# Expert stages with tiles ordered by half of the tokens, rows stored by slot, and W2 read at register addresses

## The chip, the cores and the metric

One core of one Trainium2 chip runs the whole program. The time is device time in microseconds (us) of one execution, the median of several runs; a profile is one more execution of the same program. All data is float32 unless a row says bf16 or f16.

## What is computed

The input x is [4, 512, 128], so there are 2048 tokens of 128 features. A mixture of 8 experts (128 to 512 to 128, with ReLU; each token goes to its best expert alone, weighted by that expert's probability) stands before and behind a block of linear attention and a quantised-GELU feed-forward layer.

```python
def _L0_ffn_ref(x, router_W, router_b, W1, b1, W2, b2):
    logits = jnp.einsum('bsd,de->bse', x, router_W) + router_b
    probs = jax.nn.softmax(logits, axis=-1)
    top1 = jnp.argmax(probs, axis=-1)
    gates = jax.nn.one_hot(top1, 8) * probs
    h = jax.nn.relu(jnp.einsum('bsd,edf->besf', x, W1) + b1[:, None, :])
    y = jnp.einsum('besf,efd->besd', h, W2) + b2[:, None, :]
    return jnp.einsum('bse,besd->bsd', gates, y)

x = x + 0.5 * _L0_ffn_ref(_layernorm(x), ...)
x = x + _L0_attn_ref(_layernorm(x), ...)     # linear attention, then w2(table_gelu(w1(layernorm(x))))
x = x + 0.5 * _L0_ffn_ref(_layernorm(x), ...)
```

## The kernel before

The five engines' programs are written out by hand and meet at semaphores; there is no scheduler, so the order on each engine is the order of the code. The tokens are 16 blocks of 128 (T = 16), 4 blocks to each of the 4 sequences (a "group", NG = 4). The two expert stages, m = 0 and m = 1, run the same code.

**Route.** When the top expert of each token is known (`oh`), PE counts ranks (`ranks`, L655), DVE works out where each token goes in a list that is sorted by expert, each expert's part being filled up to whole tiles of 128 rows. That makes at most NT = 23 tiles. DVE writes the expert of each tile (`eid`), the one-hot tables `inq` and `inr` (L977, L980); POOL (the GpSimd engine) multiplies `inq` by the token number (`inqt`, L434); 16 small matmuls (`sources`, L676) turn the tables into the list of the token that stands in each row. DVE copies that out as `srcu` (rows to gather) and `dstu` (rows to scatter).

**Tiles.** For each tile k: POOL gathers 128 rows of the normalised input from DRAM with an indirect DMA (L424, into one of 8 buffers `Xg`); SP (the engine that only issues DMAs here) reads the tile's expert number into a register (L307: a TENSOR_LOAD of one value, a FUSED_REGOPS and a SEQ_ASSERT that check its bounds) and copies that expert's W1, W2, b1, b2 (578 KB) from `ew` into one of 8 buffers `ewc`, all inside SBUF (L311). PE turns the rows (`turn`, L683), multiplies by W1 (`up`, L690) and by W2 (`down`, L702); ACT takes the first product out with ReLU into `hT` (L491); DVE copies the turned rows (`take_x`, L994) and adds b2 (`take_y`, L999, into `ysb`). PE's order is turn(k+2), up(k+1), down(k).

**Back to tokens.** POOL scatters each tile's 128 rows to DRAM in token order (L430), between the gathers, which run 10 tiles ahead. When all 23 scatters have landed, SP reads the four groups back (L327) into `Yg` (the same memory as `xnT`). A group is then combined, x += gate * Yg: by DVE (L1013) or by POOL (L450, L452). After stage 0 DVE combines groups 0 and 1, POOL groups 2 and 3, each followed by layer-norm statistics (DVE) and a `normaliser` on POOL (L372 to L395); attention on group 0 starts as soon as its rows are normalised, and its numerators (PE L788) follow in DVE's order behind `begin(2)`, the statistics of group 2. After stage 1 DVE combines groups 0, 2, 3 and POOL group 1, and SP stores the output (L334).

**Between.** PE fills known waits with dummy bf16 matmuls (`keep_warm`, L625, 128x512). The attention's own weights are loaded by SP (L297, L299) behind the expert weights and ahead of the first tile's copy.

Of the kernel before, what the change touches and what calls it, by code (L numbers as in the profile page):

```python
# [5 lines left out]
P = 128  # L6
D = 128
B = 4
S = 512
TOK = B * S  # L10
T = TOK // P
# [11 lines left out]
NT = (TOK + NE * (P - 1)) // P  # L23
UNROLL = 8
# [4 lines left out]
POOL_GROUP = 1  # L29
# [6 lines left out]
W1_AT, W2_AT, B1_AT, B2_AT, EW = 0, F, F + FC * D, F + FC * D + FC, F + FC * D + FC + D  # L36
# [6 lines left out]
def macaron_kernel(nc, x_d, g1_d, b1_d, wq_d, wk_d, wv_d, wo_d, g2_d, b2_d, w1_d, w2_d,  # L43
# [10 lines left out]
    y_scr = nc.dram_tensor("y_scratch", [TOK + NT * P, D], f32, kind="Internal").ap()  # L54
    xn_scr_v = xn_scr.rearrange("(t p) d -> p t d", p=P)
    y_scr_v = y_scr[0:TOK, :].rearrange("(t p) d -> p t d", p=P)

    ctx = ExitStack()
    with ctx:
# [3 lines left out]
        def sem(name):  # L63
# [32 lines left out]
        ltE = sb("ltE", [P, NE, NE])  # L96
# [27 lines left out]
        empty = sb("empty", [P, NT])  # L124
        inq = sb("inq", [P, T, NT], f16)
        inqt = sb("inqt", [P, T, NT], f16)
        inr = sb("inr", [P, T, P], f16)
        srcu = sb("srcu", [P, NT], u32)
        dstu = sb("dstu", [P, NT], u32)

        Xg = sb("Xg", [P, UNROLL, D])
        ewc_own = sb("ewc_own", [P, UNROLL - 4, EW])
# [25 lines left out]
        act_flat, qb_flat = actT.rearrange("p s c n -> p (s c n)"), qb.rearrange("p c n -> p (c n)")  # L158
        ewc = ([ewc_own[:, u, :] for u in range(UNROLL - 4)]
               + [act_flat[:, u * EW:(u + 1) * EW] for u in range(3)] + [qb_flat[:, 0:EW]])  # L160
# [31 lines left out]
        inqt_ready = sem("inqt_ready")  # L192
# [3 lines left out]
        dst_ready = sem("dst_ready")  # L196
# [8 lines left out]
        y_scattered = sem("y_scattered")  # L205
        yg_in = [sem(f"yg_in{g}") for g in range(NG)]
# [34 lines left out]
        out_by_pool = sem("out_by_pool")  # L241
# [42 lines left out]
        def _(sp):  # L284
# [5 lines left out]
            sp.dma_start(ew[:, :, B2_AT:EW], eb2_d.unsqueeze(0).broadcast_to([P, NE, D])).then_inc(ew_in, 16)  # L290
            sp.dma_start(ew[:, :, W1_AT:W1_AT + F], ew1_d.rearrange("e p f -> p e f")).then_inc(ew_in, 16)
            for e in range(NE):
                sp.dma_start(ew[:, e, W2_AT:B1_AT].rearrange("p (c d) -> p c d", d=D),  # L293
                             ew2_d[e, :, :].rearrange("(c p) d -> p c d", p=P)).then_inc(ew_in, 16)
# [898 lines left out]
```

## Time and profile before

| | us |
|---|---|
| median of 3 runs | 259.72 (258.79 to 260.72) |
| the profiled execution | 261.39 |
| its span | 259.4 |
| busy PE / POOL / ACT / DVE | 211.6 / 139.3 / 116.2 / 114.9 |
| mean granted TensorE clock | 0.915 of 2.4 GHz |

The profiled execution is 2.0 us longer than its span and 0.6% longer than the median. The span has seven stretches, cut where PE's work changes: the front and first route until 32.6 us, stage 0's tiles until 80.7, the way back to tokens and the first steps of attention until 105.1 (the numerators of group 0), attention and feed-forward until 176.3, the second route until 191.3, stage 1's tiles until 239.3, and the tail. PE is busy 82% of the span, but its dummy matmuls are 40.3 us of that.

### The profile page before, as it was taken

To read this page: it belongs to the slowest core of one execution; us is meant where nothing else is said; L and a number is where in the kernel's file an instruction comes from. 1 tells how busy PE (TensorE), PEld (TensorE's weight loads), DVE (VectorE), ACT (ScalarE), POOL (GpSimd) and SP (SyncE) were. 2 spreads that over 40 slices of the span, in tenths; PEclk is the share of its full clock that TensorE was granted. 3 is DMA by queue.
4 is the path that set the end of the run, shared out by engine and by line. 5 is a ranking of instruction groups with operands and counts; after the bars stand their busy time and mean duration, and the time that the engine had idled before them with its cause. 6 is when DMAs were issued, how large, how long until landed. Compare 5 with 4: busy or idle time off the path is not lost.

```text
span 259.4 us, 4330 instructions
## 1 busy us (share of the span) xinstructions
PE 211.6 (82%) x1464; PEld 168.1 (65%) x1464; DVE 114.9 (44%) x448; ACT 116.2 (45%) x311; POOL 139.3 (54%) x200
## 2 busy tenths in 40 slices
PE   6998499999897687899878999889969999698000
PEld 3843199999894235877743777864459999597000
DVE  3697012222220265666678779658512223122050
ACT  2700036656551026798869736560026565354000
POOL 5813757777777179831224244210377777777430
PEclk9998759999999689599999999999799999999755
DMA  6999799999931500000000001011799999831174
GB/s 183 295 355 262 235 386 395 344 382 375 376 98 51 159 23 3 1 0 3 0 1 0 0 4 40 27 57 40 283 358 384 356 372 371 305 58 53 41 202 121
DMA packets 30726, 45.36 MB, mean 175 GB/s; under 512 B 3728, under 2 KB 22192, under 8 KB 30704
## 3 DMA queue, kind: packets, MB, share of 16 engines
q1 hardware_dynamic: 25648, 38.01, 40.3%
q0 software_dynamic: 2944, 6.04, 8.1%
q10 hardware_dynamic: 2112, 1.05, 1.4%
q8 instruction: 11, 0.18, 0.3%
q14 instruction: 11, 0.09, 0.1%
HBM read 11.69 MB, written 6.16 MB: 69 GB/s over the span
## 4 chain that ended last, share of the span: by engine, by line
PE 47%; DMA 12%; SPq 11%; POOL 10%; DVE 8%; issue 5%; ACT 5%; DVEq 0%; POOLq 0%
PE bank L690 12%; PE bank L702 11%; SPq L293 6%; DMA Xg<-xn_scratch,srcu 6%; POOL y_scratch L430 6%; PE bank L829 6%; PE bank L820 4%; DMA xnT<-y_scratch 3%; POOL Xg L424 2%; PE bank L788 2%; PE bank L683 2%; PE bank L764 2%; DMA y_scratch<-ysb,dstu 2%; DVE x L1013 2%; DMA ewc_own<-ew 1%
## 5 line engine op out<-in xcount | busy, mean ns | idle before, releaser
L424 POOL DMA_INDIRECT Xg<-xn_scratch,srcu x46 | 44.5, 967 | 20.7 <-issue 11.6
L430 POOL DMA_INDIRECT y_scratch<-ysb,dstu x46 | 45.2, 982 | 16.1 <-issue 12.5
L491 ACT ACTIVATE hT<-bank,ewc_own 128x128 f32<-128x128 f32 x96 | 27.4, 368 | 57.3 <-PE bank L690 56.6
L625 PE MATMUL bank<-ones_bf 128*128 128x512 bf16 x139 | 40.3, 443 | 5.8 <-DMA y_scratch<-ysb,dstu 3.2
L372 POOL TENSOR_SCALAR vin<-mv 128x4 f32<-128x4 f32 x16 | 3.6, 224 | 50.8 <-DVE mv L899 50.3
L625 PEld LDWEIGHTS bank<-ones_bf 128*128 128x128 bf16 x139 | 14.6, 113 | 25.1 <-issue 8.1
L690 PE MATMUL bank<-xT,ewc_own 128*128 128x128 f32 x192 | 27.4, 289 | 2.5 <-DMA ewc_own<-ew 2.5
L690 PEld LDWEIGHTS bank<-xT,ewc_own 128*128 128x128 f32 x192 | 24.9, 203 | 2.9 <-DMA ewc_own<-ew 2.9
L491 ACT ACTIVATE hT<-bank,actT 128x128 f32<-128x128 f32 x72 | 20.6, 369 | 13.5 <-PE bank L690 13.5
L702 PE MATMUL bank<-ewc_own,hT 128*128 128x128 f32 x192 | 26.0, 280 | 0.0
L702 PEld LDWEIGHTS bank<-ewc_own,hT 128*128 128x128 f32 x192 | 24.1, 197 | 0.0
L999 DVE TENSOR_TENSOR ysb<-bank,ewc_own 128x128 f32<-128x128 f32 x24 | 7.0, 292 | 35.9 <-PE bank L702 35.9
L994 DVE COPY xT<-bank 128x128 f32<-128x128 f32 x46 | 13.0, 283 | 20.0 <-PE bank L683 20.0
L702 PE MATMUL bank<-actT,hT 128*128 128x128 f32 x144 | 19.2, 276 | 0.7 <-ACT hT L491 0.7
L690 PE MATMUL bank<-xT,actT 128*128 128x128 f32 x144 | 19.0, 275 | 0.0
L683 PE MATMUL bank<-ident,Xg 128*128 128x128 f32 x46 | 13.2, 288 | 6.8 <-DMA Xg<-xn_scratch,srcu 6.8
L702 PEld LDWEIGHTS bank<-actT,hT 128*128 128x128 f32 x144 | 17.5, 192 | 1.1 <-ACT hT L491 1.1
L690 PEld LDWEIGHTS bank<-xT,actT 128*128 128x128 f32 x144 | 17.5, 192 | 0.0
L820 PE MATMUL bank<-h1T,w 128*128 128x512 f32 x32 | 15.3, 608 | 1.4 <-ACT h1T L563 0.9
L999 DVE TENSOR_TENSOR ysb<-bank,actT 128x128 f32<-128x128 f32 x18 | 5.3, 292 | 25.2 <-PE bank L702 25.2
L829 PE MATMUL bank<-w,actT 128*128 128x128 f32 x128 | 15.1, 276 | 0.3 <-ACT actT L571 0.3
L829 PEld LDWEIGHTS bank<-w,actT 128*128 128x128 f32 x128 | 14.6, 192 | 0.3 <-issue 0.3
(146 smaller groups left out, 349.7 us busy)
## 6 DMA issues: line engine op xcount, KB each, us to landing
ewc_own<-ew SPq DMA_DIRECT2D x24, 578.0 KB
actT<-ew SPq DMA_DIRECT2D x18, 578.0 KB, 5.0
qb<-ew SPq DMA_DIRECT2D x4, 578.0 KB
ew<-in_L_ffn_W_dram SPq DMA_DIRECT2D x1, 2048.0 KB, 11.2
ew<-in_L_ffn_W_dram SPq DMA_DIRECT2D x8, 256.0 KB, 7.4
xnT<-y_scratch SPq DMA_DIRECT2D x8, 256.0 KB, 3.7
x<-in_L_attn_x_dram SPq DMA_DIRECT2D x4, 256.0 KB, 3.7
xn_scratch<-xn ACTq DMA_DIRECT2D x4, 256.0 KB, 7.0
```

The source lines that it names most:

```text
L293: sp.dma_start(ew[:, e, W2_AT:B1_AT].rearrange("p (c d) -> p c d", d=D), ew2_d[e, :, :].rearrange("(c p) d -> p c d", p=P)).then_inc(ew_in ...
L424: g.indirect_dma_start(out=Xg[:, k % UNROLL, :], out_offset=None, in_=xn_scr, in_offset=bass.IndirectOffsetOnAxis(ap=srcu[:, k:k + 1], axis=0)
L430: g.indirect_dma_start(out=y_scr, out_offset=bass.IndirectOffsetOnAxis(ap=dstu[:, k:k + 1], axis=0), in_=ysb[:, k, :], in_offset=None).the ...
L491: last = A(hT[:, t.slot, c * P:(c + 1) * P], bank[2 + t.parity][:, c * P:(c + 1) * P], ACT.Relu, bias=ewc[t.ahead][:, B1_AT + c:B1_AT + c ...
L625: mm(bank[2][:, :], ones_bf[:, :], bc(ones_bf[:, :].unsqueeze(1), [P, 4, P]), start=True, stop=True)
L683: nc.tensor.transpose(bank[t.parity][:, 0:P], Xg[:, t.ahead, :], ident[:, :]).then_inc(xg_T, 1)
L690: last = mm(bank[2 + t.parity][:, c * P:(c + 1) * P], ewc[t.ahead][:, c * P:(c + 1) * P], xT[:, t.slot, :], start=True, stop=True)
L702: last = mm(bank[4 + t.parity][:, 0:D], hT[:, t.slot, c * P:(c + 1) * P], ewc[t.ahead][:, W2_AT + c * D:W2_AT + (c + 1) * D], start=c == 0 ...
L820: mm(bank[2 + n % 3][:, :], w1[:, c * P:(c + 1) * P], h1T[:, b % 2, :], start=True, stop=True).then_inc(u_ps, 1)
L829: last = mm(bank[6 + b % 2][:, j * P:(j + 1) * P], actT[:, b % 2, c, j * P:(j + 1) * P], w2[:, c, :], start=c == 0, stop=c == FC - 1)
L994: v.tensor_copy(xT[:, t.slot, :], bank[t.parity][:, 0:P]).then_inc(xT_ready, 1)
L999: v.tensor_tensor(out=ysb[:, t.k, :], in0=bank[4 + t.parity][:, 0:D], in1=ewc[t.ahead][:, B2_AT:EW], op=ALU.add).then_inc(y_ready, 1)
```

## The change

Both expert stages are rebuilt on four points.

1. **Tile order.** The list of rows is sorted first by half of the tokens and then by expert. The 23 tiles stay 23; the first 15 of them (EARLY) are enough for the first 1024 tokens. A tile's number in the list is worked out by three small steps of DVE and PE in turn (`tile_list`), and POOL works `eid` out of it; POOL's `inqt` is gone (the token number goes into `inr`).
2. **Back to tokens.** SP stores each tile's 128 rows as they are to `slot_scratch` (64 KB, L329 of the new file), in its tile loop, and POOL gathers them back by token: 8 indirect DMAs for the first 8 blocks once the first 15 tiles are stored (`bring_early`), 8 more once all are (`bring_late`). The 23 scatters and the four reads are gone.
3. **W2 stays.** Only W1, b1, b2 are copied per tile (128x644, 322 KB); PE reads W2 straight from `ew` at an address that it works out from a register. SP and PE therefore each load all 23 expert numbers into registers with one instruction ahead of their tiles (`load_list`, then 46 bounds-check instructions).
4. **Order around it.** The attention's weights are loaded in SP's tile loop of stage 0 (tiles 8 to 17); DVE combines group 0 and takes its statistics among its last three tiles of stage 0 (`begin_first`); after stage 1 DVE combines all four groups; several `keep_warm` counts change (14 ahead of the first tile become 7, 16 ahead of `sources` become 2, 1, 2 and 8).

The core of the diff:

```diff
-W1_AT, W2_AT, B1_AT, B2_AT, EW = 0, F, F + FC * D, F + FC * D + FC, F + FC * D + FC + D
+W1_AT, B1_AT, B2_AT, W2_AT, EW = 0, F, F + FC, F + FC + D, F + FC + D + FC * D
+CW = W2_AT
+        def load_list(eng, table, most):
+            return nc.values_load_multi_w_load_instructions(table[0:1, 0:NT], [eng.engine], min_val=0, max_val=most)[1]
 # SP
-                def expert(t):
-                    return sp.value_load(eid[0:1, t.k:t.k + 1], min_val=0, max_val=NE - 1)
-                    sp.dma_start(ewc[t.ahead], ew[:, bass.ds(e, 1), :].squeeze(1)).then_inc(ewc_in[t.ahead], 16)
+                    sp.dma_start(ewc[t.ahead], ew[:, bass.ds(e, 1), 0:CW].squeeze(1)).then_inc(ewc_in[t.ahead], 16)
+                def store_slots(k):
+                    sp.dma_start(slot_scr_v[:, k, :], ysb[:, k, :]).then_inc(y_stored[k >= EARLY], 16)
                 sp.wait_ge(eid_ready, m + 1)
+                experts = load_list(sp, eid, NE - 1)
                 for k in range(NT):
-                    e = expert(t)
                     if k >= UNROLL:
                         sp.wait_ge(y_ready, m * NT + 1 + k - UNROLL)
-                    load_weights(t, e)
-                sp.wait_ge(y_scattered, 16 * NT * (m + 1))
-                for g in range(NG):
-                    sp.dma_start(Yg[:, g * GT:(g + 1) * GT, :],
-                                 y_scr_v[:, g * GT:(g + 1) * GT, :]).then_inc(yg_in[g], 16)
+                        store_slots(k - UNROLL)
+                    load_weights(t, experts[k])
+                    if m == 0 and 0 <= k - UNROLL < len(attention_weights):
+                        sp.dma_start(*attention_weights[k - UNROLL]).then_inc(w_in, 16)
+                for k in range(NT - UNROLL, NT):
+                    sp.wait_ge(y_ready, m * NT + 1 + k)
+                    store_slots(k)
 # POOL
-                for k in range(NT):
-                    scatter(k)
-                    if k + AHEAD < NT:
-                        gather(k + AHEAD)
+                for k in range(NT):
+                    gather(k)
+                pool.wait_ge(posu_ready, m + 1)
+            def bring_early(m):
+                pool.wait_ge(y_stored[0], 16 * EARLY * (m + 1))
+                for group in range(HGT):
+                    bring_back(group)
+            def bring_late(m):
+                pool.wait_ge(y_stored[1], 16 * (NT - EARLY) * (m + 1))
+                for group in range(HGT, NG):
+                    bring_back(group)
+            def bring_back(group):
+                here = slot_scr[0:(EARLY if group < HGT else NT) * P, :]
+                for t in range(group * GT, (group + 1) * GT):
+                    g.indirect_dma_start(out=Yg[:, t, :], out_offset=None, in_=here,
+                                         in_offset=bass.IndirectOffsetOnAxis(ap=posu[:, t:t + 1], axis=0)
+                                         ).then_inc(yb_in[group], 16)
 # PE
+            def load_experts(m):
+                pe.wait_ge(eid_ready, m + 1)
+                return load_list(pe, eid, NE - 1)
-                                  ewc[t.ahead][:, W2_AT + c * D:W2_AT + (c + 1) * D], start=c == 0, stop=c == FC - 1)
+                                  ew[:, bass.ds(e[k], 1), W2_AT + c * D:W2_AT + (c + 1) * D].squeeze(1), start=c == 0, stop=c == FC - 1)
             ranks(0)
-            keep_warm(WARM_ROUTE)
+            keep_warm(2)
+            tile_list(0)
+            keep_warm(WARM_ROUTE // 2)
             sources(0)
-            keep_warm(WARM_GATHER)
-            experts(0)
+            e = load_experts(0)
+            keep_warm(WARM_GATHER // 2)
+            pe.wait_ge(w2_in, 16 * NE)
+            experts(0, e)
```

What this does to the order on two engines. First PE, from `sources(0)` to the first `down` of stage 0; before:

```order
L676 MATMUL bank4<-inqt,inr 128x23 [waits inr_ready] x15
L625 MATMUL bank2<-ones_bf 128x512 x14
L683 MATMUL bank0<-ident,Xg 128x128 [waits g_in0]
L683 MATMUL bank1<-ident,Xg 128x128 [waits g_in1]
L690 MATMUL bank2<-xT,ewc_own 128x128 [waits xT_ready,ewc_in0]
L690 MATMUL bank2<-xT,ewc_own 128x128 x3
L683 MATMUL bank0<-ident,Xg 128x128 [waits g_in2]
L690 MATMUL bank3<-xT,ewc_own 128x128 [waits xT_ready,ewc_in1]
L690 MATMUL bank3<-xT,ewc_own 128x128 x3
L702 MATMUL bank4<-ewc_own,hT 128x128 [waits hT_ready]
L702 MATMUL bank4<-ewc_own,hT 128x128 x3
```

and now:

```order
L736 MATMUL bank4<-inq,inr 128x23 [waits inr_ready] x15
L281 TENSOR_LOAD eid [waits eid_ready]
L281 ISA x46
L671 MATMUL bank2<-ones_bf 128x512 x7
L748 MATMUL bank0<-ident,Xg 128x128 [waits g_in0,w2_in]
L748 MATMUL bank1<-ident,Xg 128x128 [waits g_in1]
L755 MATMUL bank2<-xT,ewc_own 128x128 [waits xT_ready,ewc_in0]
L755 MATMUL bank2<-xT,ewc_own 128x128 x3
L748 MATMUL bank0<-ident,Xg 128x128 [waits g_in2]
L755 MATMUL bank3<-xT,ewc_own 128x128 [waits xT_ready,ewc_in1]
L767 ISA [waits hT_ready]
L767 MATMUL bank4<-ew,hT 128x128
```

The register load and its 46 checks stand between `sources` and the dummy matmuls, of which 7 are left behind them and none beside them; in `down`, one register instruction stands ahead of each of the four matmuls.

Second POOL, from the last rows that it moves for stage 0 to the combine of group 2; before (L430 is the scatter, L372 and L395 are the first and last steps of a normaliser):

```order
L424 DMA Xg<-xn_scratch,srcu 128x128 [waits xg_T]
L430 DMA y_scratch<-ysb,dstu 4992x128 [waits y_ready] x10
L372 TENSOR_SCALAR vin<-mv 128x4 [waits stats_ready]
L388 TENSOR_SCALAR vin<-mv 128x4
L389 TENSOR_SCALAR nmean<-mv 128x4
L393 TENSOR_TENSOR rstd<-vin,mhalf 128x4 [waits pool_chain]
L395 TENSOR_TENSOR shift<-rstd,nmean 128x4 [waits pool_chain]
```

and now, the second normaliser and what follows it:

```order
L391 TENSOR_SCALAR vin<-mv 128x4 [waits stats_ready]
L407 TENSOR_SCALAR vin<-mv 128x4
L408 TENSOR_SCALAR nmean<-mv 128x4
L412 TENSOR_TENSOR rstd<-vin,mhalf 128x4 [waits pool_chain]
L414 TENSOR_TENSOR shift<-rstd,nmean 128x4 [waits pool_chain]
L412 TENSOR_TENSOR rstd<-vin,mhalf 128x4
L414 TENSOR_TENSOR shift<-rstd,nmean 128x4 [waits pool_chain]
L485 DMA xnT<-slot_scratch,posu 128x128 [waits y_stored1]
L485 DMA xnT<-slot_scratch,posu 128x128 x7
L493 TENSOR_TENSOR xnT<-xnT,gate 128x512 [waits yb_in2]
L495 TENSOR_TENSOR x<-xnT,x 128x512 [waits pool_chain]
```

Before, the moves end with ten scatters and the two normalisers and the combine follow with nothing between; now eight gathers (of the late half) stand between the normaliser of group 1 and the combine of group 2.

## Rows read from the trace of the kernel before

**Rows 1.** Stretches: us; busy us of PE, PEld, DVE, ACT, POOL; clock, DMA share, GB/s.
```profile
32.60:80.70 48.10, 46.89 (x390) 46.10 (x391) 10.80 (x44) 26.32 (x92) 35.02 (x37) 0.95 0.84 320
80.70:105.10 24.40, 17.13 (x74) 8.30 (x72) 10.28 (x40) 6.60 (x14) 15.44 (x25) 0.81 0.19 56
...
191.30:239.30 48.00, 44.82 (x390) 43.62 (x389) 11.22 (x45) 26.31 (x92) 36.42 (x39) 1.00 0.76 279
...
185.00:187.40 2.40, 2.40 (x7) 0.88 (x6) 0.66 (x4) 0.00 (x0) 1.57 (x2) 0.50 0.62 245
```

**Rows 2.** Timeline of PE in stage 0's tiles: start, us, what, [idle before].
```profile
57.10 1.06 PE L690 MATMUL bank<-xT,actT 128*128 128x128 f32 x8
...
59.00 1.06 PE L690 MATMUL bank<-xT,actT 128*128 128x128 f32 x8
```

**Rows 3.** The page's costliest groups: busy, mean ns, idle before, releaser.
```profile
L625 PE MATMUL bank<-ones_bf 128*128 128x512 bf16 x139 | 40.3, 443 | 5.8 <-DMA y_scratch<-ysb,dstu 3.2
...
L683 PE MATMUL bank<-ident,Xg 128*128 128x128 f32 x46 | 13.2, 288 | 6.8 <-DMA Xg<-xn_scratch,srcu 6.8
```

**Rows 4.** Timeline of all engines ahead of stage 0's tiles.
```profile
18.22 3.79 SPq L293 DMA_DIRECT2D ew<-in_L_ffn_W_dram  x2
...
23.18 4.87 PE L625 MATMUL bank<-ones_bf 128*128 128x512 bf16 x14
...
28.86 0.29 DVE L994 COPY xT<-bank 128x128 f32<-128x128 f32 x1 [4.32 <-PE bank L683]
...
32.57 0.80 PE L690 MATMUL bank<-xT,ewc_own 128*128 128x128 f32 x2 [2.50 <-DMA ewc_own<-ew]
```

**Rows 5.** Line L307, SP's register loads: ns min/median/max, first and last start.
```profile
L307 SPq TENSOR_LOAD <-eid x46: 267/798/1097, 27.9 to 220.7; - x46
L307 SPq FUSED_REGOPS  x46: 152/152/176, 28.4 to 221.4; - x46
L307 SPq SEQ_ASSERT  x46: 18/18/29, 28.6 to 221.6; - x46
```

**Rows 6.** Chain of waits, SP between two of these instructions: start, us, what.
```profile
28.56 0.04 issue
```

**Rows 7.** Line L311, SP's weight copies: ns min/median/max, first and last start.
```profile
L311 SPq FUSED_REGOPS  x46: 46/48/51, 28.7 to 221.9; - x46
...
DMA to landing us min/median/max: 4.8/5.0/5.8
```

**Rows 8.** Line L688, PE's own wait for the first tile's turned rows.
```profile
L688 PEldq EVENT_SEMAPHORE  x1: 51/51/51, 29.7 to 29.7; - x1
```

**Rows 9.** Timeline of all engines ahead of stage 1's tiles.
```profile
184.37 4.87 PE L625 MATMUL bank<-ones_bf 128*128 128x512 bf16 x14
...
186.91 0.95 POOL L424 DMA_INDIRECT Xg<-xn_scratch,srcu  x1 [0.30 <-issue]
...
191.30 0.95 PE L690 MATMUL bank<-xT,ewc_own 128*128 128x128 f32 x7
```

**Rows 10.** Timeline of all engines between stage 0 and the numerators.
```profile
89.35 1.14 DVE L1013 SCALAR_TENSOR_TENSOR x<-xnT,gate,x 128x128 f32<-128x128 f32 x4 [8.36 <-DMA xnT<-y_scratch]
...
91.90 0.35 POOL L372 TENSOR_SCALAR vin<-mv 128x4 f32<-128x4 f32 x1 [6.76 <-DVE mv L899]
...
98.93 1.04 POOL L450 TENSOR_TENSOR xnT<-xnT,gate 128x512 f32<-128x512 f32 x1
...
105.07 1.33 PE L788 MATMUL bank<-KVm,phiq 128*128 128x144 f32 x4 [0.90 <-DVE KVm L1072]
```

**Rows 11.** Chain of waits in the tail: the last scatter until it has landed.
```profile
243.04 2.23 DMA y_scratch<-ysb,dstu
```

**Rows 12.** Timeline of the tail: combine of group 0, the output's four stores.
```profile
248.18 1.14 DVE L1013 SCALAR_TENSOR_TENSOR x<-xnT,gate,x 128x128 f32<-128x128 f32 x4 [8.60 <-DMA xnT<-y_scratch]
...
249.35 5.18 SPq L334 DMA_DIRECT2D out_dram<-x  x4
```

**Rows 13.** Line L59, the end of POOL's program: ns, start.
```profile
L59 POOLq DRAIN  x1: 8903/8903/8903, 250.3 to 250.3; - x1
```

More of the change, by code:

```diff
@@ L204, in macaron_kernel @@
         y_ready = sem("y_ready")
-        y_scattered = sem("y_scattered")
-        yg_in = [sem(f"yg_in{g}") for g in range(NG)]
+        y_stored = [sem(f"y_stored{h}") for h in range(HALVES)]
+        w2_in = sem("w2_in")
+        yb_in = [sem(f"yb_in{g}") for g in range(NG)]
         combined = sem("combined")
@@ L460, in _ @@
             move_rows(0)
+            bring_early(0)
             for at in range(NG, NG + 2 * B):
-                if at == NG + 2:
-                    combine(0, 2, combined)
-                    combine(0, 3, combined)
+                if at == NG + HGT:
+                    bring_late(0)
+                    for group in range(HGT, NG):
+                        combine(0, group, combined)
                 normaliser(at)
@@ L1007, in experts, with begin_first @@
                     take_y(k)
+                    if m == 0 and k >= BEGIN0:
+                        begin_first(k - BEGIN0)
+            combine_done = {}
+            def begin_first(j):
+                if j == 0:
+                    dve.wait_ge(yb_in[0], 16 * GT)
+                if j < GT:
+                    combine_done[j] = later(v.scalar_tensor_tensor(out=x[:, j, :], in0=Yg[:, j, :], scalar=gate[:, j:j + 1],
+                                                                   in1=x[:, j, :], op0=ALU.mult, op1=ALU.add))
+                if j >= 1:
+                    dve.wait_ge(dve_chain, combine_done[j - 1])
+                    stat_done = later(v.bn_stats(stat[:, j - 1, :], x[:, j - 1, :]))
+                if j == GT:
+                    dve.wait_ge(dve_chain, stat_done)
+                    for t in range(GT):
+                        last = v.bn_aggr(mv[:, t, :], stat[:, t, :])
+                    last.then_inc(stats_ready, 1)
             def combine(m, g):
-                dve.wait_ge(yg_in[g], 16 * (m + 1))
+                dve.wait_ge(yb_in[g], 16 * GT * (m + 1))
                 for t in range(g * GT, (g + 1) * GT):
@@ L1043, in begin @@
             def begin(b):
-                if b < 2:
+                if b == 0:
+                    for j in range(NT - BEGIN0, GT + 1):
+                        begin_first(j)
+                    dve.wait_ge(stats_ready, LN_AT["a", 0])
+                    return
+                if b < HGT:
                     link(combine(0, b))
                 else:
-                    dve.wait_ge(combined, b - 1)
+                    dve.wait_ge(combined, b - HGT + 1)
                 statistics("a", b, x)
```

242 lines of the change are left out of this document (134 added, 108 removed).

## The prediction

> **What bounds the kernel now.** I read the table of stretches first. In the two tile stretches PE is busy 46.9 of 48.1 us and 44.8 of 48.0 us [rows 1]: these 96 us are PE's own work, and no faster transfer shortens them below what PE needs. What PE needs is the distance from one tile's `up` to the next in the undisturbed middle: 57.10 to 59.00, so 1.90 us a tile [rows 2]. 23 tiles are 43.7 us; with the last tile's wait for its ReLU and the pipeline's ends I take 44.5. So each stretch holds about 3.5 us that isn't work at full speed. In stage 0 most of it is the clock: it was granted at 0.95 over the stretch, so 0.05 x 48.1 = 2.4 us, all at the start, after PE had stood 2.50 us waiting for the first weights [rows 1, 4]. The other part is late gathers: PE waited 6.8 us in all for gathered rows ahead of `turn` [rows 3], a part of them ahead of the stretches. I put 1.1 us into stage 0's stretch and, with what else a late tile holds up, 3.4 into stage 1's, which makes the two agree (48.1 - 2.4 - 1.1 = 44.6; 48.0 - 3.4 = 44.6).
>
> Then the stretches between. Behind stage 0's tiles 24.4 us pass until the numerators [rows 1]: the last scatters, the reads, then combine (89.35), a normaliser (91.90), the next, the combine of group 2 on POOL (98.93), the numerators (105.07) [rows 10]. Ahead of the tiles PE runs 14 dummy matmuls from 23.18 and from 184.37 [rows 4, 9], which it could do without: their time is spare as long as the first rows and weights are not there.
>
> **What the change removes.** The gathers no longer share POOL with 23 scatters. A gather costs POOL 0.95 + 0.30 = 1.25 us [rows 9]; alone, that is faster than PE's 1.90 a tile, so the waits inside the stretches go. The weight copy shrinks from 578 to 322 KB, and so does its 5.0 us to landing [rows 7]. Removed as well are the last scatter's landing and the read back on the path.
>
> **What it adds ahead of the tiles.** This is the largest cost. Before its tiles PE now loads 23 registers and checks each. Per value SP spends 0.152 + 0.018 us [rows 5], and some 0.04 us stand behind each instruction [rows 6]: 0.25 us, times 23 is 5.8 us. PE runs no such instruction before; I bound the price by SP's other register instruction, 46 ns [rows 7], which gives 23 x (0.046 + 0.018 + 0.08) = 3.3 us, and by the 0.152. I take 5.8, since the same pair is issued. The load itself costs 0.27 us quiet and up to 1.10 beside traffic [rows 5]; I take 0.5 in stage 0 and 0.4 in stage 1, as for one value. None of it overlaps earlier work of PE's queue: the wait of tile 0's `up`, L688, was taken only at 29.7, although the rows that it waits for had been copied by 28.86 + 0.29 = 29.15; it stood in the queue behind the turn of tile 1, whose rows were late [rows 4, 8]. So the list begins when `sources` is out, where the dummy matmuls begin now: 23.15 and 184.35 [rows 4, 9]. Behind it PE is cold: the 7 dummy matmuls left run at the lower of the two levels, 1.2 GHz, as they do after `sources` now (0.50 granted over 2.4 us of them [rows 1]), and so take the 0.44 us that they take on the mean over the program [rows 3], most of which are cold: 3.0 us for 7. Then turn and copy, 0.8.
>
> - Stage 0: 23.15 + 0.5 + 5.8 + 3.0 + 0.8 = 33.25 for the first `up`, where 32.57 stands [rows 4]: +0.7. SP's own list is covered: its W2 issues end at 18.22 + 3.79 = 22.0 [rows 4], the attention's weights no longer follow, and with 1.1 + 5.8 and at most 3.5 for a copy of 322 KB the first weights are there at 32.4.
> - Stage 1: 184.35 + 0.4 + 5.8 + 3.0 + 0.8 = 194.35, where 191.30 stands [rows 9]: +3.05. If the 7 dummies ran at 2.4 GHz, in half the time, each stage would be 1.5 us earlier.
>
> The new route (three steps between DVE and PE) takes the place of DVE's sums over experts and of POOL's `inqt`; rows for it don't exist. What is removed and what is added are both some six small DVE steps, so I cost it at nothing, with -0.5 to +1.5 us a stage as its bounds; the list's start moves with it.
>
> **The tiles.** 44.5 us, and 0.7 for a start partly at the lower clock (nothing in stage 1 now, 2.4 in stage 0): 45.2, against 48.1 and 48.0: -2.9 and -2.8. The four register instructions in `down` cost at least 0.046 + 0.04 each, 0.34 us a tile; they wait for `hT`, which is ready while `up` of the next tile still runs, so I cost them at nothing; the cover is that `up` of 1.06 us [rows 2]. SP issues a store, a copy and, ten times, a weight load per tile, three issues of about half a microsecond against 1.90.
>
> **Behind stage 0.** From the last `down` the new order on POOL is: rest of `begin_first` (0.3 for `take_y`, about 1.85 of the 2.55 us that 89.35 to 91.90 shows), two normalisers (91.90 to 98.93, 7.0 [rows 10]), eight late gathers (8 x 1.25 = 10.0), then the combine of group 2 and what hangs on it until the numerators (98.93 to 105.07, 6.1 [rows 10]; less 0.5 that DVE was late for it): 0.3 + 1.85 + 7.0 + 10.0 + 5.65 = 24.8, against 24.4. So the early half saves the wait for scatters and reads, but the late gathers stand on POOL ahead of the combine that the numerators wait for: +0.4. This is where I expect the change's gain to be given back.
>
> **Tail.** Before: from the tiles' end, 239.3, to the last output store's issue, 249.35 + 5.18 - 0.5 = 254.0 [rows 12], 14.7 us. Now: 0.3 for `take_y`, 2.3 for the last store (the last scatter took 2.23 from issue to landing [rows 11]), 0.65 to POOL's first gather (an estimate, two thirds of its 0.95), 7 x 1.25 = 8.75 to its last, 2.5 until it lands, a combine of 1.14 [rows 12]: 15.7, so +1.0. POOL's end, which is last of all (its drain runs 8.9 us from 250.3 [rows 13], 11.0 behind the tiles), comes later by as much: its last gather begins 0.3 + 2.3 + 0.65 + 8.75 = 12.0 behind them.
>
> **Sum.** Stage 0: +0.7 - 2.9 + 0.4 = -1.8. Stage 1: +3.05 - 2.8 + 1.0 = +1.25. Together -0.55, on the profiled execution 261.39 - 0.55 = 260.8; that execution is 0.6% over the median, so 259.2 for the median. The measurement can tell about 1% from no change (2.6 us): I forecast no change that can be told. The forecast's own range, with the route's bounds, is 257 to 262.5.
>
> **Rivals.**
>
> *The load is paid per register (slower).* Nothing in the trace loads more than one value at once. If every further register cost between the check's 0.152 and a whole quiet load's 0.267 us [rows 5], 22 of them cost 3.3 to 5.9 us, and the list stands alone on PE in both stages: 4.6 x 2 = +9.2, so 260.8 + 9.2 = 270.0, or 268.4 for the median (up to 270.9). It decides as soon as a further register costs more than 0.07 us, when 2 x 22 x 0.07 = 3.1 us lift the median over 262.3. For it: a load of one value varies from 0.27 to 1.10 with traffic, so it is a round trip. Against it: one instruction, whose trips may overlap. The Trainium skill (Runtime: NRT & Kernel Launch, Instruction fetch mechanics) says that such a load costs about 200 ns for each register even in bulk; by it a list would take some 4.6 us more, an estimate. The trace has 267 ns for one register, of the same size, and nothing for 23; the rule speaks for this rival.
>
> *Register instructions hold PE in the tiles (slower).* If they are not covered, 23 x 4 x 0.086 = 7.9 us a stage, +15.8: 276.6, or 275 for the median. Against it: PE's queue has over a microsecond between `hT` and `down`.
>
> *The list is cheap and PE is warm (faster).* At 46 ns a check [rows 7] a list is 2.4 us shorter; with the dummies at 2.4 GHz 1.5 more. Stage 1 gains 3.9; stage 0 only about 1, since its weights land at 32.4: -4.9, 255.9, so 254.3 for the median. For it: PE's sequencer may not be SP's. Against it: PE stands idle for the list, and after less idle than that the clock was low [rows 1, 4].
>
> **How the numbers follow.** The forecast 0.41, the load per register 0.31, the hold in the tiles 0.06, the cheap list 0.22. The time is the forecast's. The range goes from the cheap list's end, 254.0, to the per-register case's, 270.0 and leaves out the hold in the tiles and the outer parts of both ends, under 2 in 10. Faster by over 1% (under 257.1): the cheap list and a little of the forecast, 0.25. Slower by over 1% (over 262.3): the two slow rivals and a little of the forecast, 0.38. Within 1%: 0.37.
>
> **What would show it.** In the profile after: PE's TENSOR_LOAD and its checks, their time from first to last (6.3 us forecast, 11 by the first rival, 4 by the third); the first `up` of each stage 0.7 and 3.05 us later relative to `sources`; the tile stretches at 45.2 us with no idle ahead of `turn`; POOL's late gathers right ahead of the combine of group 2, which ends last before the numerators; a tail 1 us longer. The prediction is wrong if the list on PE is not what the first `up` waits for, if the tiles' step is over 1.90 us, or if the numerators wait for something other than POOL's combine.

## The result and the profile after

The changed kernel takes 264.78 us (median of 10 runs, 263.08 to 266.02), the kernel before 260.08 beside it: a ratio of 1.0193, 95% interval 1.0146 to 1.0240. It is slower by about 2%; 259.2 and no change were forecast. The profiled execution took 264.33 us (before: 261.39), its span is 262.6. Executions of one kernel differ by some 2%: the ratios leave out those over 1.5% above their kernel's fastest, and the traces of e6 and e8 below are of two such executions (261.16 and 263.05 us, against medians of 259.02 and 259.62), so their stretches are read for order and cause, not for their last microsecond.

The table of stretches of the kernel after (us, busy us of PE, PEld, DVE, ACT, POOL, clock, DMA share, GB/s), cut at its own boundaries, answers to [rows 1]:

```profile
36.00:81.00 45.00, 44.21 (x390) 43.75 (x391) 11.45 (x47) 26.13 (x92) 21.51 (x23) 1.00 0.68 212
81.00:106.10 25.10, 8.07 (x46) 4.68 (x44) 8.62 (x37) 8.03 (x17) 19.63 (x28) 0.83 0.09 25
198.20:243.90 45.70, 44.93 (x389) 44.39 (x389) 10.66 (x44) 26.12 (x92) 21.38 (x23) 0.98 0.59 193
```

The tiles take 45.0 and 45.7 us instead of 48.1 and 48.0, so the change did what it says there: the lower clock at the start of stage 0 is gone (1.00 granted instead of 0.95), and the profile's page shows no idle time ahead of `turn` any more, where [rows 3] had 6.8 us:

```profile
L671 PE MATMUL bank<-ones_bf 128*128 128x512 bf16 x92 | 27.9, 436 | 22.1 <-issue 17.4
...
L748 PE MATMUL bank<-ident,Xg 128*128 128x128 f32 x46 | 12.7, 286 | 0.0
```

That is not the work of the later start: in e1 below, whose tiles start 5 us earlier relative to `sources`, they take 45.3 and 45.0 us.

What is new is in the first of the two rows: 17.4 us of idle time of PE ahead of dummy matmuls, ended by nothing but PE's own queue. It is two pieces, one a stage. PE's timeline ahead of stage 0:

```profile
20.72 2.57 PE L736 MATMUL bank<-inq,inr 128*128 128x23 f16 x16
32.10 3.17 PE L671 MATMUL bank<-ones_bf 128*128 128x512 bf16 x7 [8.81 <-issue]
35.06 0.63 PE L748 MATMUL bank<-ident,Xg 128*128 128x128 f32 x2
36.02 1.16 PE L755 MATMUL bank<-xT,ewc_own 128*128 128x128 f32 x8 [0.33 <-DVE xT L1064]
```

and ahead of stage 1, where the first `up` starts 12.5 us behind `sources` (before: 6.8):

```profile
194.24 3.17 PE L671 MATMUL bank<-ones_bf 128*128 128x512 bf16 x7 [8.61 <-issue]
...
198.16 1.97 PE L755 MATMUL bank<-xT,ewc_own 128*128 128x128 f32 x8 [0.33 <-DVE xT L1064]
```

The register list itself, by line (ns min/median/max, first and last start, us), which answers to [rows 5]:

```profile
L281 SPq FUSED_REGOPS  x46: 147/147/181, 23.1 to 190.7; - x46
L281 SPq SEQ_ASSERT  x46: 18/18/29, 23.3 to 190.9; - x46
L281 PEldq FUSED_REGOPS  x46: 146/146/165, 25.4 to 194.0; - x46
L281 PEldq SEQ_ASSERT  x46: 18/18/28, 25.7 to 194.2; - x46
L281 SPq TENSOR_LOAD <-eid x2: 1840/1944/2047, 21.0 to 183.2; - x2
L281 PEldq TENSOR_LOAD <-eid x2: 2105/2193/2281, 23.1 to 185.4; - x2
```

One load of 23 values takes PE 2.2 us, and the checks run from 25.4 until PE's dummies start at 32.10: 6.7 us, 0.29 a value.

Where the 3.2 us between the two spans (259.4 and 262.6) come from, each stretch from its first to its last matmul in the two traces: `sources` to the first `up` +3.5 and +5.8; tiles -3.1 and -2.2; to the numerators +0.75; attention and route +0.1; tail -1.5. The 5.3 us saved in the tiles and 1.5 in the tail are paid with 9.3 ahead of the tiles.

### The profile page after: what moved, and what is told of

The parts are those of the page before. It is cut to its first block, busy times and chain, and to the rows that moved or that the text cites. A ratio compares the mean times of both kernels' runs of the same rounds, so it can differ in the third digit from the quotient of the medians.

```text
span 262.6 us, 4546 instructions
## 1 busy us (share of the span) xinstructions
PE 196.5 (75%) x1433; PEld 161.2 (61%) x1433; DVE 115.1 (44%) x452; ACT 115.8 (44%) x311; POOL 123.4 (47%) x196
## 4 chain that ended last, share of the span: by engine, by line
PE 56%; issue 14%; POOL 11%; DVE 8%; ACT 5%; DMA 3%; SPq 1%; POOLq 1%; DVEq 0%
PE bank L755 13%; PE bank L767 13%; POOL xnT L485 8%; PE bank L889 6%; PE bank L671 6%; PE bank L880 4%; PE bank L824 3%; PE bank L848 2%; PE bank L748 2%; PE bank L736 2%; POOL rstd L412 2%; PE bank L696 1%; DMA rb<-in_L_ffn_router_b_dram 1%; ACT hT L537 1%; PE bank L861 1%
## 5 line engine op out<-in xcount | busy, mean ns | idle before, releaser
L537 ACT ACTIVATE hT<-bank,ewc_own 128x128 f32<-128x128 f32 x184 | 52.3, 369 | 77.4 <-PE bank L755 72.9
L767 PE MATMUL bank<-ew,hT 128*128 x368 | 49.0, 276 | 1.5 <-ACT hT L537 1.5
L755 PE MATMUL bank<-xT,ewc_own 128*128 128x128 f32 x368 | 49.5, 279 | 0.7 <-DVE xT L1064 0.7
L755 PEld LDWEIGHTS bank<-xT,ewc_own 128*128 128x128 f32 x368 | 45.6, 195 | 1.4 <-issue 1.4
L767 PEld LDWEIGHTS bank<-ew,hT 128*128 128x128 f32 x368 | 44.8, 192 | 2.3 <-issue 2.3
L671 PE MATMUL bank<-ones_bf 128*128 128x512 bf16 x92 | 27.9, 436 | 22.1 <-issue 17.4
L485 POOL DMA_INDIRECT xnT<-slot_scratch,posu x32 | 31.0, 969 | 27.6 <-issue 16.0
L959 DVE BATCH_NORM_STATS2 stat<-x 128x6 f32<-128x128 f32 x44 | 9.6, 280 | 14.6 <-POOL x L495 10.7
L748 PE MATMUL bank<-ident,Xg 128*128 128x128 f32 x46 | 12.7, 286 | 0.0
L617 ACT ACTIVATE actT<-qb,gelu_bias 128x512 f32<-128x512 int16 x16 | 10.8, 714 | 3.7 <-DVE qb L1207 3.7
L1202 DVE TENSOR_SCALAR ysb<-bank 128x512 f32<-128x512 f32 x16 | 10.9, 682 | 1.3 <-PE bank L880 1.2
```

The source lines that it names most:

```text
L485: g.indirect_dma_start(out=Yg[:, t, :], out_offset=None, in_=here, in_offset=bass.IndirectOffsetOnAxis(ap=posu[:, t:t + 1], axis=0)).then_ ...
L537: last = A(hT[:, t.slot, c * P:(c + 1) * P], bank[2 + t.parity][:, c * P:(c + 1) * P], ACT.Relu, bias=ewc[t.ahead][:, B1_AT + c:B1_AT + c ...
L671: mm(bank[2][:, :], ones_bf[:, :], bc(ones_bf[:, :].unsqueeze(1), [P, 4, P]), start=True, stop=True)
L748: nc.tensor.transpose(bank[t.parity][:, 0:P], Xg[:, t.ahead, :], ident[:, :]).then_inc(xg_T, 1)
L755: last = mm(bank[2 + t.parity][:, c * P:(c + 1) * P], ewc[t.ahead][:, c * P:(c + 1) * P], xT[:, t.slot, :], start=True, stop=True)
L767: last = mm(bank[4 + t.parity][:, 0:D], hT[:, t.slot, c * P:(c + 1) * P], ew[:, bass.ds(e[k], 1), W2_AT + c * D:W2_AT + (c + 1) * D].squee ...
```

## The experiments

Times are medians. "First" is the time from the end of the last of `sources` to the first `up` in the two stages, "numerators" from the end of stage 0's tiles to the numerators, worked out from the matmul records of each trace, and "tail" the time from the last tile's end to the end of the span.

| kernel | us | ratio to before (95%) | first, 0 / 1 | tiles, 0 / 1 | numerators | tail |
|---|---|---|---|---|---|---|
| before | 260.08 | | 9.2 / 6.8 | 48.1 / 48.0 | 24.4 | 20.1 |
| changed | 264.78 | 1.0193 (1.0146 to 1.0240) | 12.7 / 12.5 | 45.0 / 45.8 | 25.2 | 18.7 |
| e1_no_checks | 254.03 | 0.9745 (0.9683 to 0.9806) | 7.6 / 7.5 | 45.3 / 45.0 | 25.2 | 18.7 |
| e2_dummies_first | 261.42 | 1.0050 (1.0011 to 1.0088) | 9.9 / 9.6 | 45.8 / 47.0 | 25.2 | 18.7 |
| e3_before_list | 268.37 | 1.0291 (1.0227 to 1.0355) | 12.7 / 13.5 | 46.7 / 46.2 | 24.6 | 20.2 |
| e4_w2_copied | 268.91 | 1.0308 (1.0244 to 1.0372) | 9.2 / 9.4 | 49.8 / 46.9 | 28.1 | 19.8 |
| e5_numerators_first | 260.96 | 1.0027 (0.9989 to 1.0065) | 12.5 / 12.5 | 44.9 / 45.5 | 12.9 | 18.7 |
| e6_load_per_tile | 259.02 | 0.9962 (0.9921 to 1.0003) | 6.7 / 6.6 | 48.8 / 46.7 | 27.5 | 19.4 |
| e7_three | 252.07 | 0.9712 (0.9626 to 0.9798) | 7.7 / 7.0 | 46.2 / 45.9 | 13.0 | 18.7 |
| e8_sp_checks | 259.62 | 0.9976 (0.9929 to 1.0023) | 8.6 / 9.2 | 47.3 / 49.1 | 25.2 | 18.7 |
| e9_w2_alone | 261.39 | 1.0035 (1.0000 to 1.0069) | 6.6 / 6.3 | 48.5 / 48.6 | 26.5 | 20.4 |
| e10_up_first | 252.34 | 0.9695 (0.9640 to 0.9750) | 6.3 / 5.5 | 46.4 / 48.2 | 13.0 | 18.7 |
| e11_dve_combines | 254.95 | 0.9778 (0.9740 to 0.9816) | 7.3 / 7.1 | 48.0 / 47.6 | 24.3 | 16.3 |
| e12_pe_checks | 267.56 | 1.0242 (1.0178 to 1.0305) | 14.2 / 14.2 | 45.2 / 45.1 | 25.2 | 18.7 |

### Is it the list? e1, e12, e8, e3

The changed kernel without the checks behind the list:

```diff
-  ... [eng.engine], min_val=0, max_val=most)[1]
+  ... [eng.engine], min_val=0, max_val=most, skip_runtime_bounds_check_because="clamped by ALU.min")[1]
```

> The changed kernel without the bounds checks behind its two register lists (46 register instructions less on SP and on PE in each stage; the one load of 23 values stays). Theory A, the list on PE is what the first tile waits for: PE's idle time ahead of the dummy matmuls falls from 8.8 and 8.6 us to the load's 2.3, the first product of stage 0 starts near 30 (36.0 with the checks), that of stage 1 near 192 (198.2); about 12 us less, 252.5. Rival B, the list only covers waits for the first rows and weights, and the way back to tokens is what made the kernel slower: the first products start no earlier than before the change (32.6 and 191.3 plus what moved them), 3 us less in all at most, 261 to 264.

254.03 us, 10.7 less than with the checks, and 2.5% under the kernel before. The first products come 5.2 and 5.0 us earlier relative to `sources`. Theory A holds. The load did not stay at 2.3: it takes 3.76 us, of which PE's timeline shows 3.62 as idle time, and the next thing waited for is the rows of tile 1:

```profile
27.41 3.15 PE L672 MATMUL bank<-ones_bf 128*128 128x512 bf16 x7 [3.62 <-issue]
30.35 0.42 PE L749 MATMUL bank<-ident,Xg 128*128 128x128 f32 x1
31.09 0.47 PE L749 MATMUL bank<-ident,Xg 128*128 128x128 f32 x1 [0.32 <-DMA Xg<-xn_scratch,srcu]
31.36 1.48 PE L756 MATMUL bank<-xT,ewc_own 128*128 128x128 f32 x8
```

The same edit on one engine alone: checks on SP's list only (e8), on PE's only (e12).

> The changed kernel with bounds checks on SP's list alone, none on PE's. It tells whether SP's own list stands right behind PE's. If it does: the first weights land at 29.2 + 3.5 = 32.7 in stage 0 and near 195 in stage 1, so the first products come 3 us earlier than in the changed kernel and 1.5 to 6 later than without any checks: 258 to 259. If PE's list alone is the cost: 254, as without any checks.

> The changed kernel with bounds checks on PE's list alone, none on SP's: with no checks on either (254.0), on SP's alone (259.6) and on both (264.8) it completes the square. Theory A, PE's list stands on the way by itself: its load of 2.2 to 3.8 us and its checks of 6.5 us put the first products at 36 to 37.5 and 198 to 199.5, so 264 to 267. If SP's checks were the cost: 254 to 256.

With SP's checks alone 259.62; PE is at `turn` at 28.7 then and waits for the weights that SP's list holds back until its last check at 29.1 (PE's timeline of e8):

```profile
32.22 2.08 PE L755 MATMUL bank<-xT,ewc_own 128*128 128x128 f32 x8 [2.27 <-DMA ewc_own<-ew]
```

So SP's list stands right behind PE's: leaving out PE's checks alone gains 5.2 of the 10.7 us. With PE's checks alone it takes 267.56, even more than with both. The reason is the load, whose time depends on what SP does meanwhile. Line L281 of e12:

```profile
L281 SPq TENSOR_LOAD <-eid x2: 1845/1946/2047, 21.3 to 185.4; - x2
L281 PEldq TENSOR_LOAD <-eid x2: 3742/3764/3786, 23.4 to 187.6; - x2
```

Where SP works its checks off (the changed kernel, e8), PE's load takes 2.2 us; where SP goes on to issue its weight copies (e1, e12), 3.8; those 1.6 us are what e12's first products come later (14.2 instead of 12.7 and 12.5). That PE's load meets those copies fits all four kernels, and not every transfer does it: in stage 0 of e3 and e9, SP issues the attention's weights during the load, which takes 2.29 us there. What in the copies slows it down was not tried.

The list alone, added to the kernel before (loaded and checked on PE, values unused):

```diff
             sources(0)
-            keep_warm(WARM_GATHER)
+            load_experts(0)
+            keep_warm(WARM_GATHER // 2)
... (the same in stage 1)
```

> The kernel before, with PE loading the 23 expert numbers and checking them behind its sources (the values are not used; 7 dummy matmuls behind the list instead of 14, as in the change). It prices the list alone. Theory A: the first product at 36 instead of 32.6, and 5.6 us later in stage 1; 3.4 + 5.6 = 9 us more, 269. Rival B, the list is covered by waits or given back in the tiles, where gathers come with more lead: 0 to 4 us more, 260 to 264.

268.37, 2.9% above the kernel before: the price of PE's list, without any other part of the change. PE's timeline of e3 has the same idle time ahead of the dummies:

```profile
32.00 3.17 PE L625 MATMUL bank<-ones_bf 128*128 128x512 bf16 x7 [8.76 <-issue]
```

The tiles give back 1.4 and 1.8 us. In stage 0 that is mostly the start, which no longer waits for weights (4.4 us from the first `up` to the third instead of 5.6). In stage 1 it is the gathers, which come with more lead: the later steps from one `up` to the next are 1.0 us over 1.90 in all instead of 3.0.

### Can it be hidden? e2, e6, e10

The 7 dummies ahead of the list, so that they run while PE's queue works it off:

```diff
-            e = load_experts(0)
             keep_warm(WARM_GATHER // 2)
+            e = load_experts(0)
... (the same in stage 1)
```

> The changed kernel with the 7 dummy matmuls issued ahead of PE's register list instead of behind it, in both stages. Theory A: they run on the array while PE's queue works the list off, so the first product comes 3.2 us earlier in each stage (32.9 and 195.0); the first one or two tiles then run at 1.2 GHz, which gives 1 to 2 us of it back in each stage: 260 to 262. Rival B: no change, 264.8. If the clock at the start costs all of it: no change either, but with the first product at 32.9 and 195.0 and a tile stretch longer by 3 us.

261.42: the first products come 2.9 us earlier, and 0.9 and 1.3 of it are given back in the tiles, whose start runs at the lower clock (in stage 0 the first tile's eight `up` matmuls take 2.04 us instead of 1.16). As theory A has it. PE's timeline of e2, where the 7 dummies, right behind `sources`, take 1.67 us:

```profile
23.98 1.67 PE L671 MATMUL bank<-ones_bf 128*128 128x512 bf16 x7
33.00 0.66 PE L748 MATMUL bank<-ident,Xg 128*128 128x128 f32 x2 [7.34 <-issue]
33.99 2.04 PE L755 MATMUL bank<-xT,ewc_own 128*128 128x128 f32 x8 [0.33 <-DVE xT L1064]
```

No list, but one load with its checks per tile on both engines, on PE ahead of each `down`:

```diff
                 def down(k):
                     t = Tile(k)
+                    e = load_one(pe, k)
                     pe.wait_ge(hT_ready, m * NT + 1 + t.k)
```

> The changed kernel without lists: SP loads and checks each tile's expert number ahead of that tile's copy, as before the change, and PE does the same ahead of each tile's second product (one TENSOR_LOAD and two checks per tile in PE's queue). Theory A: the first products start when rows and weights are there, near 29 and 190.5 (36.0 and 198.2 with the lists), and if the loads fit into the 1.4 us by which PE's queue runs ahead of its array, the tile stretches stay at 45 us: 14 us less, 250.5. Rival D, register work holds PE in the tiles: 0.5 to 1 us more for each of 46 tiles, 273 to 297 less the 14 saved ahead of them, so 262 to 283, with tile stretches of 56 us or more.

259.02, 8.5 us more than theory A said and still no sign of rival D: PE's tiles keep their distance, 48.38 to 50.28, so 1.90 us, with a load, two checks and four register instructions in each of them.

```profile
48.38 1.06 PE L754 MATMUL bank<-xT,ewc_own 128*128 128x128 f32 x8
49.27 1.06 PE L767 MATMUL bank<-ew,hT 128*128 x8
50.17 0.27 PE L747 MATMUL bank<-ident,Xg 128*128 128x128 f32 x1
50.28 1.06 PE L754 MATMUL bank<-xT,ewc_own 128*128 128x128 f32 x8
```

Two other things cost time. The tiles start at the lower clock (0.95 and 0.94 granted over the two stretches; in stage 0 PE had stood idle for 3.97 us): the way from the first `up` to the third takes 1.5 and 0.9 us more than in the changed kernel. And in stage 0 SP runs out. Beside a load and its checks it stores a tile, copies weights and loads attention weights; its timeline shows 2.5 us from one tile's store to the next, more than PE's 1.90. PE then waits for copies (the later steps of stage 0 are 2.3 us over 1.90 in all), and the numerators come late (27.5 instead of 25.2); that late stores hold up the early gathers there was not traced. On SP, unlike on PE, the list does save time in the tiles.

```profile
58.06 0.33 SPq L333 DMA_DIRECT2D slot_scratch<-ysb  x1
58.52 0.50 SPq L329 DMA_DIRECT2D ewc_own<-ew  x1
59.06 0.59 SPq L349 DMA_DIRECT2D gb<-in_L_attn_ln_g_dram  x1
60.59 0.33 SPq L333 DMA_DIRECT2D slot_scratch<-ysb  x1
```

### The halves: e5, e7, e4, e9

In the changed kernel POOL's late gathers stand where the prediction put them, between the normaliser of group 1 and the combine of group 2; from the timeline of all engines, which answers to [rows 10]:

```profile
82.91 0.35 POOL L391 TENSOR_SCALAR vin<-mv 128x4 f32<-128x4 f32 x1 [3.91 <-DVE mv L1096]
...
90.16 1.08 POOL L485 DMA_INDIRECT xnT<-slot_scratch,posu  x1 [0.16 <-issue]
...
99.48 0.94 POOL L485 DMA_INDIRECT xnT<-slot_scratch,posu  x1 [0.30 <-issue]
100.44 1.06 POOL L493 TENSOR_TENSOR xnT<-xnT,gate 128x512 f32<-128x512 f32 x1
...
102.87 0.87 DVE L959 BATCH_NORM_STATS2 stat<-x 128x6 f32<-128x128 f32 x4 [10.75 <-POOL x L495]
...
106.14 2.29 PE L848 MATMUL bank<-KVm,phiq 128*128 128x144 f32 x8 [12.36 <-DVE KVm L1167]
```

Group 0 is ready 9.0 us earlier than before (82.91 against 91.90), and PE then waits 12.36 us ahead of the numerators: DVE makes their inputs only behind the statistics of group 2, for which it waits 10.75 us on POOL's combine. e5 changes only the order in which DVE and ACT take their work: DVE's two steps go to the end of batch 0's pass, and on ACT the normalising of group 2 goes from ahead of the keys of batch 1 to behind the residual's input of batch 1.

```diff
             phi_k(0)
-            begin(2)
             phi_q(0)
             for b in range(B):
                 mask_kv(b)
-                if b == 0:
-                    begin(3)
...
                 if b + 1 < B:
                     phi_q(b + 1)
+                if b == 0:
+                    begin(2)
+                    begin(3)
...
-                    if b + 2 < B:
+                    if 0 < b and b + 2 < B:
                         normal1(b + 2)
                     take_kv(b + 1)
...
                     attention_input(b + 1)
+                    if b == 0:
+                        normal1(2)
```

> The changed kernel with another order between the stages: DVE does the query map, the mask and the division of batch 0 and the key and query maps of batch 1 ahead of the statistics of groups 2 and 3, and ACT normalises group 2 behind the keys and queries of batch 1. The lists stay. Theory A, the late gathers on POOL hold the numerators only through this order: the numerators start near 95 instead of 106.1, and since the rows of group 2 still come at 108, 3 to 6 us of that remain at the second route: 259 to 262. Rival C, everything behind waits for groups 2 and 3 anyway: the numerators are early but the second route is not, 264 to 265.

260.96, 3.8 us less than the changed kernel. The numerators start at 93.61; group 2's rows still come at 109, so 12.3 us earlier at the numerators leave 3.9 at the second route (the sum of both stretches is 100.8 instead of 104.7). PE's timeline of e5:

```profile
93.61 1.25 PE L850 MATMUL bank<-KVm,phiq 128*128 128x144 f32 x8 [0.21 <-DVE KVm L1169]
...
109.36 0.90 PE L817 MATMUL bank<-ident,h 128*128 128x128 f32 x3 [9.35 <-ACT h L576]
```

So the early half does save time, and the order of DVE and ACT, not the number of gathers alone, gave it back.

e7 joins e1, e2 and e5:

> The changed kernel without the lists' bounds checks, with the 7 dummy matmuls ahead of the list, and with the order of e5 between the stages. If the three are independent: 254.0 (without checks) less 3 (dummies under the list, the first tiles partly at 1.2 GHz) less 3 to 6 (order) = 245 to 248. If the dummies are needed right ahead of the tiles or rows and weights come no earlier: 250 to 254.

252.07, 2.9% under the kernel before and the fastest with e10. In the traces the order keeps its gain (101.1 us from the end of stage 0's tiles to the second `sources`, 104.9 in e1); the dummies' place gives next to nothing at the first products, because the rows of tile 1 are waited for (31.23, behind 1.97 us of waiting), and the tiles, which now start at the lower clock, take 0.9 us more in each stage than in e1. e10 puts tile 0's first product ahead of that wait (`turn(0)`, `up(0)`, `turn(1)`):

> The kernel of e7 (no bounds checks, dummies ahead of the list, other order between the stages) with the first product of tile 0 ahead of the turning of tile 1. In e7 the first product waits 2 us in PE's queue behind the turn of tile 1, whose rows land late. If that queue order is what holds the start now: the first products 2 us earlier (29.5 and 184), 1 to 2 us of it kept in each stage, 249 to 250.5. If tiles 1 and 2 wait for their rows anyway: 251 to 252, as e7.

252.34, not to be told from e7. In stage 1 the second alternative came: the first product is 1.5 us earlier relative to `sources`, and the tiles take 2.3 us more, with 1.19 us of waiting for the rows of a later tile. In stage 0 the first product starts at 29.50 and the tiles keep that lead (they end at 75.88 instead of 77.73); 1.3 us of it are gone by the second route, which was not traced.

Then each half of the change alone. W2 copied per tile as before, halves and stores kept:

```diff
-CW = W2_AT
+CW = EW
...
-  ew[:, bass.ds(e[k], 1), W2_AT + c * D:W2_AT + (c + 1) * D].squeeze(1), ...
+  ewc[t.ahead][:, W2_AT + c * D:W2_AT + (c + 1) * D], ...
```

> The changed kernel with W2 copied per tile again (578 KB copies, buffers as before the change), so PE loads no list and runs its 14 dummy matmuls; order by halves, stores by slot and gathers by token stay, and SP still has its list. Theory A: the first products wait for SP's list and copy instead: 29.1 + 5.0 = 34 in stage 0 and about 196 in stage 1; 2 us less in each, 260 to 261. Rival B: no change, 264 to 265, since the way back to tokens is as it was.

268.91, a miss for both theories: 4 us more than the changed kernel, though PE loads nothing. The first products come 3.5 and 3.1 us earlier (theory A: 2), but the tiles start at the lower clock behind a wait for weights, which costs 2.1 and 1.2 us on the way from the first `up` to the third. In stage 0 PE also waits for copies inside the tiles (the later steps are 2.8 us over 1.90 in all), and the numerators come late (28.1). From 38.6 to 60 us the DMA engines are busy all the time (share 1.00; the changed kernel 0.77). That 578 KB a tile, the stores and the attention's weights together are too much is likely but not shown, as the kernel before has 0.99 from 36 to 60 us without such waits. PE's timeline of e4; three of the eight weight buffers lie in the memory of `actT`:

```profile
60.09 1.16 PE L758 MATMUL bank<-xT,actT 128*128 128x128 f32 x8 [0.40 <-DMA actT<-ew]
63.98 1.16 PE L758 MATMUL bank<-xT,actT 128*128 128x128 f32 x8 [1.73 <-DMA actT<-ew]
```

W2 at register addresses in the kernel before, with the small copies and PE's list (without checks) of the change, scatters kept:

```diff
-W1_AT, W2_AT, B1_AT, B2_AT, EW = 0, F, F + FC * D, F + FC * D + FC, F + FC * D + FC + D
+W1_AT, B1_AT, B2_AT, W2_AT, EW = 0, F, F + FC, F + FC + D, F + FC + D + FC * D
...
-  ewc[t.ahead][:, W2_AT + c * D:W2_AT + (c + 1) * D], ...
+  ew[:, bass.ds(e[k], 1), W2_AT + c * D:W2_AT + (c + 1) * D].squeeze(1), ...
```

> The kernel before with the W2 part of the change alone: 322 KB copies, W2 read at register addresses, the 23 numbers loaded into PE's registers without bounds checks (one load, then 7 dummy matmuls); scatters, reads and the order of tiles as before, SP's loads per tile as before. Theory A (the register list without checks costs 3.7 us that the waits for rows and weights cover, and the shorter copy helps): the first products at 31.5 and 0 to 2 us later than before in stage 1, the tile stretches at 46 to 47 us, since POOL still moves gathers and scatters in turn: 1 to 4 us less than before, 256 to 259. Rival, the halves and stores are what gains in the variants without checks: no change, 260.

261.39, no gain, as the rival says: the first products are early, but POOL's gathers and scatters, 2.56 us for the two, still set the pace, and what is gained at the start is waited for at the end of the tiles (the last full steps are 2.4 to 2.6 us):

```profile
73.51 0.33 PE L688 MATMUL bank<-ident,Xg 128*128 128x128 f32 x1 [0.44 <-DMA Xg<-xn_scratch,srcu]
```

Neither half gained anything alone in these two runs. e4 says less than e9, as it keeps SP's checked list; copies of 578 KB without that list were not run. That the small copy makes room for the stores and the stores free POOL fits both.

### The tail: e11

The prediction had the tail 1.0 us longer; it is 1.5 shorter. In the kernel before, only POOL's last combine is moved to DVE, and SP stores the outputs in order of the groups:

```diff
-            combine(1, POOL_GROUP, out_by_pool)
...
             for g in range(NG):
-                if g != POOL_GROUP:
-                    combine(1, g).then_inc(out_ready, 1)
+                combine(1, g).then_inc(out_ready, 1)
```

> The kernel before with the last combine taken from POOL: after stage 1 DVE combines all four groups and the outputs are stored in order, as in the change. It asks whether POOL's drain sets the end. If it does: POOL's last work is the last scatter (244.0 instead of 251.6), and the program ends with the last output's landing, 1 to 2 us earlier, 258 to 259. If not: the same 260, or slightly more since DVE does four more blocks.

254.95, 2.2% faster and more than the 1 to 2 us expected, from an edit that touches only the tail; 3.85 us of it are seen there (20.14 to 16.29). The rest lies in other stretches, most of it ahead of stage 0's first `up` (7.3 us instead of 9.2), where the two kernels have the same code, and was not traced to the edit. POOL's drain, which ends its program, in e11:

```profile
L59 POOLq DRAIN  x1: 11965/11965/11965, 238.5 to 238.5; - x1
...
L59 SPq COMPARE_BRANCH  x1: 33/33/33, 254.0 to 254.0; - x1
```

It ends at 250.5, which is 7.6 us behind POOL's last scatter (242.84) and no longer the end: SP, which waits for the last output, is (254.0). Before, the drain ended at 259.2 [rows 13], 7.6 behind POOL's last combine and 2.4 behind the end of SP's wait for the last output (256.8). So 2.2 of the 3.85 us are the drain, which no longer ends last, and 1.65 are outputs that land earlier. In the changed kernel:

```profile
L67 POOLq DRAIN  x1: 16505/16505/16505, 245.8 to 245.8; - x1
...
L67 SPq COMPARE_BRANCH  x1: 41/41/41, 261.0 to 261.0; - x1
```

POOL is last again, at 262.3, 6.4 us behind its last gather (255.90). So POOL's own end sets the end of both kernels.

## Why the prediction was wrong

**The step that failed is the price of the list on PE.** The prediction put "The load itself" at 0.5 and 0.4 us, "as for one value", and the checks at 5.8. The load took 2.28 and 2.10, the checks 6.7: from the start of the list to the first `up` 12.9 and 12.7 us, where 10.1 and 10.0 were forecast. That is 5.5 us in the two stages, 3.5 of them from the load and 1.8 from the checks. A check's two instructions were priced right (0.146 + 0.018 us), the gaps behind them were not: SP worked its 23 checks off in 5.8 us, PE in 6.6.

None of the prediction's three signs of being wrong came: the first `up` does wait for the list, the step is 1.90 us, the numerators wait behind POOL's combine. A size was wrong, not the path.

**How the misses add up.** The profiled execution is 3.5 us over its forecast (264.33 against 260.8): +5.5 ahead of the tiles, some +0.5 in the stretches behind that, -2.5 in the tail. That the tail hid nearly half of the list's miss is luck. The medians are 5.6 us apart (264.78 against 259.2), since the prediction took its median 0.6% under the profiled execution, and the changed kernel's profiled execution lies 0.2% under its median.

**The first rival's mechanism was the case, at about half its price.** A further register costs PE (2.19 - 0.31) / 22 = 0.086 us, with 0.31 for a load of one value (median in e6), and SP (1.94 - 0.27) / 22 = 0.076. The rival's price was 0.15 to 0.267, its point of decision 0.07: the load alone lifts the forecast by 3.5 us, to 262.7, just over the 262.3 at which the prediction said it would turn. The Trainium skill (Runtime: NRT & Kernel Launch, Instruction fetch mechanics) has about 200 ns for a register even in bulk. These loads, from a table in SBUF, do not show that: 0.086 us is under half of it, and beside SP's copies, with 3.76 us for the list, it is 0.16.

**Held:** the list does not overlap anything in PE's queue, since the dummies start when it ends (e1, e3). The dummies run at 1.2 GHz (0.50 granted): 3.17 us for 7, 3.0 forecast. The tiles, 45.2 forecast, took 45.0 and 45.8. Register instructions don't hold PE in the tiles, though the cover is thinner than the "over a microsecond" of the prediction: in the changed kernel's trace a tile's `hT` is ready at 57.03, the first weight load of its `down` starts at 57.47, and the four instructions run from 57.07 to 57.50. Behind stage 0, 24.8 forecast, 25.2 measured, and for the reason given (e5).

**The tail missed by 2.5 us, the other way.** Its last output store is issued 14.8 us behind the tiles, not 15.7. POOL's first late gather begins 2.1 us behind them, not 3.25: the last store has landed 1.6 us behind its `take_y`, not 2.3, and the gather follows 0.2 us later, not 0.65. And POOL's drain was taken to follow its last work by the same time as before; it took 6.4 us instead of 7.6.

**The cheap list**, the third rival, did not come: at 146 ns a check costs PE what it costs SP, and with the gaps it is 0.29 us a value on PE and 0.25 on SP.

## What to carry to other kernels

That a register list is loaded by one instruction does not make it free: count a price for each register and for each bounds check, on every engine that holds the list, and ask which engine's list stands behind the one that is mended. Work on an in-order queue that nothing else needs yet belongs where the engine has slack: PE took a load per tile with its step unchanged (e6), SP did not. When a change brings results earlier, look at the fixed order of the engines that consume them; here an order of DVE and ACT that was written for late rows gave back most of what the early half saved.

## What was not expected of the hardware

- A load of 23 registers on PE takes 2.2 us, and 3.8 when SP issues its weight copies at the same time (e1, e12 against the changed kernel and e8).
- POOL's program ends 6.4 to 7.6 us behind its last work (three kernels). Giving one combine of 2.4 us, POOL's last work, to DVE made the tail of the kernel before 3.85 us shorter (e11), 2.2 of them from that end.
